# A chunked delta-rule scan moved from VectorE to TensorE and ScalarE, with the row norms behind the last filter taps

## The reference, cut to what the change touches

The program is a two-layer network. Only the attention of layer 0 is touched.

## Time and profile before

| | |
|---|---|
| time, median of 3 runs | 1895.71 us (1893.21 to 1897.57) |
| the profiled execution's own time | 1888.8 us |
| its span | 1887.0 us |
| TensorE matmul busy | 1651.2 us, 88% |
| VectorE busy | 1015.0 us, 54% |
| ScalarE busy | 543.3 us, 29% |
| GpSimd busy | 731.7 us, 39% |
| filter taps (L383), VectorE | 480 operations, 362.6 us, 820 ns each |

### The profile page before, as it was taken

One profiled execution on the slowest core, in us unless ns is written; L12 is line 12 of the kernel. 1 busy time (PEld: TensorE's weight loads), 2 busy tenths in 40 slices (PEclk: granted clock), 3 DMA queues, 4 the chain that ended last, 5 costly groups with the idle time before them and its releaser, 6 DMA issues. The chain is left out here.

```text
span 1887.0 us, 22830 instructions
## 1 busy us (share of the span) xinstructions
PE 1651.2 (88%) x8588; PEld 1106.1 (59%) x8588; DVE 1015.0 (54%) x2271; ACT 543.3 (29%) x1180; POOL 731.7 (39%) x883
## 2 busy tenths in 40 slices
PE   4389988897989898987449999999999999999997
PEld 2265746565666656574327666677576655666664
DVE  3788898989898998884631101111113333434431
ACT  3261616162533526131211122111212222222221
POOL 1238585766666675831032333432332111011100
PEclk9689899999999899979669999999999999999999
DMA  3110110111111111100422233331331000000000
GB/s 110 28 30 15 26 43 15 51 24 29 45 29 46 28 34 23 41 13 23 145 89 41 63 81 84 89 80 27 84 56 12 1 23 23 23 23 23 12 12 11
DMA packets 108317, 77.98 MB, mean 41 GB/s; under 512 B 57384, under 2 KB 101424, under 8 KB 108208
## 3 DMA queue, kind: packets, MB, share of 16 engines
q1 hardware_dynamic: 95920, 59.74, 11.2%
q0 software_dynamic: 12288, 16.79, 5.3%
HBM read 51.34 MB, written 25.17 MB: 41 GB/s over the span
## 5 line engine op out<-in xcount | busy, mean ns | idle before, releaser
L383 DVE SCALAR_TENSOR_TENSOR a_firT<-a_v_ch,a_fir_lw,a_firT 128x511 f32<-128x511 f32 (+14 forms) x480 | 362.6, 820 | 0.0
L1546 DVE TENSOR_SCALAR ex_ye<-ps,gT 128x256 f32<-128x256 f32 x64 | 30.9, 483 | 389.8 <-PE ps L1911 389.8
L1911 PE MATMUL ps<-ex_w,ex_mid 128*128 128x256 f32 x1024 | 224.0, 379 | 0.0
L1898 PE MATMUL ps<-ex_gx,ex_w 128*128 128x512 f32 x512 | 222.3, 594 | 0.0
L1911 PEld LDWEIGHTS ps<-ex_w,ex_mid 128*128 128x128 f32 x1024 | 193.9, 190 | 29.8 <-issue 4.3
L1731 POOL DMA_INDIRECT acc_dram<-ex_ye,idxT x64 | 100.2, 1566 | 278.6 <-DVE ex_ye L1546 278.4
L1794 ACT ACTIVATE ex_mid<-ps 128x512 f32<-128x512 f32 x128 | 76.4, 597 | 381.6 <-PE ps L1898 381.6
L1898 PEld LDWEIGHTS ps<-ex_gx,ex_w 128*128 128x128 f32 x512 | 97.4, 191 | 118.5 <-issue 118.2
L718 POOL TENSOR_TENSOR a_prod<-a_Yp,a_spare 128x126 f32<-128x126 f32 (+22 forms) x217 | 119.5, 551 | 110.0 <-DMA a_Yp<-y_dram 94.4
L1112 PE MATMUL ps<-a_firT,a_w_f 128*128 128x512 f32 x256 | 125.6, 614 | 20.3 <-DVE a_firT L383 20.3
L720 POOL TENSOR_TENSOR a_spare<-a_spare,a_prod 128x126 f32<-128x126 f32 (+22 forms) x217 | 114.4, 527 | 17.0
(11 more groups left out here) (279 smaller groups left out, 2981.0 us busy)
## 6 DMA issues: line engine op xcount, KB each, us to landing
ex_w<-in_L_ffn_w SPq DMA_DIRECT2D x16, 1024.0 KB, 8.9
a_xa<-in_L_attn_hidden_states SPq DMA_DIRECT2D x8, 512.0 KB, 4.1
a_xr<-in_L_attn_hidden_states SPq DMA_DIRECT2D x8, 512.0 KB, 4.7
a_Yp<-y_dram SPq DMA_DIRECT2D x16, 256.0 KB, 3.8
acc_dram<-a_xr SPq DMA_DIRECT2D x8, 512.0 KB, 2.9
xn_dram<-a_gxn SPq DMA_DIRECT2D x8, 512.0 KB, 3.2
l_xw<-acc_dram SPq DMA_DIRECT2D x8, 512.0 KB, 3.9
out<-l_xw SPq DMA_DIRECT2D x8, 512.0 KB, 2.9
```

The source lines that it names most:

```text
L383: nc.vector.scalar_tensor_tensor(out[:, kind, c, s:], v, w[:, c, n - 1 - s:n - s], out[:, kind, c, s:], ALU.mult, ALU.add).then_inc(fir_st ...
L1898: ins = mm(ps[:, up_bank(e, half, f), :], w1[j][:, c, f * P:(f + 1) * P], gx[j][:, c, half * 512:(half + 1) * 512], start=c == 0, stop=c = ...
L1911: ins = mm(dn_slot(n), mid[half][:, f, (n % 4) * CAP:(n % 4 + 1) * CAP], w2[j][:, f, :], start=f == 0, stop=f == FB - 1)
```

```diff
 NFIR = 2 * (TAPS_S + TAPS_L)
-FIR_EARLY = 20
+FIR_EARLY = 24
+FIR_JOIN = 15
 NSOLVE = 3 + 2 * 31
...
 T11 = spare[0:64].rearrange("p (n c) -> p n c", c=64)
-w_tok = [sb(f"w_tok{j}", [P, D]) for j in range(2)]
-nwT = [sb(f"nwT{t}", [P, DB, P]) for t in range(NT)]
+nwT = sb("nwT", [P, NT, DB, P])
 uadj = sb("uadj", [P, NT, D])
-S = [sb("S", [P, DB, P]), w_tok[1][:].rearrange("p (a c) -> p a c", a=DB)]
+S = sb("S", [P, 2, DB, P])
 d_tok = sb("d_tok", [P, NT, D])
...
 
+w_tok = hidT[:, 0:2, :].rearrange("p j (k d) -> p (j k) d", k=2)
 mixa = [hidT[:, j, :].rearrange("p (k d) -> p k d", k=2) for j in range(2)]
...
         nc.vector.tensor_tensor(prob[:, :, r * E:(r + 1) * E], g_ex[:], spread(g_den[:], 2, E), ALU.mult).then_inc(prob_done, 1)
-    def scan_u(d, t):
-        dve.wait_ge(ws_ps, d * 3 + t)
-        dve.wait_ge(u_in, d * 4 + 4)
-        nc.vector.tensor_tensor(uadj[:, t, :], bank(0, 0, D), uadj[:, t, :], ALU.add).then_inc(u_ready, 1)
-    def scan(d, t):
-        if t < NT - 1:
-            dve.wait_ge(s_ps, d * 3 + t + 1)
-            nc.vector.tensor_tensor(S[t % 2][:], bank(6, 0, D).rearrange("p (a c) -> p a c", a=DB), same_head, ALU.mult).then_inc(s_ready, 1)
-        dve.wait_ge(o_ps, d * 4 + t + 1)
-        nc.vector.tensor_tensor(by_head(d_tok[:, t, :]), by_head(bank(1, 0, D)),
-                                spread(rs[d % 2][:, t, H:2 * H], 2, DK), ALU.mult).then_inc(d_ready, 1)
 
     def solve_first():
...
             kq_sums(b, 0)
+            kq_sums(b, 1)
             conv(b, 5)
-            kq_sums(b, 1)
         if e is not None:
             o_norm(e, 0)
+        if b is not None:
+            scales(b)
+        if e is not None:
             o_sums(e, 1)
+        rest_of(4)
+        if e is not None:
+            o_norm(e, 1)
+        if b is not None:
+            masked_loc(b, 0)
+        rest_of(4)
+        if e is not None:
+            add_out(e, 0)
+        if b is not None:
+            masked_loc(b, 1)
         rest_of(3)
-        if b is not None:
-            scales(b)
-        if e is not None:
-            o_norm(e, 1)
-        if b is not None:
-            masked_loc(b, 0)
-        rest_of(8)
-        if e is not None:
-            add_out(e, 0)
-        rest_of(10)
         if e is not None:
...
             route_stats(e)
-        if b is not None:
-            masked_loc(b, 1)
         if b is not None and b + 1 < B:
...
     def main(b, d, e, nxt):
-        k = [0]
-        def more(n):
-            if b is not None:
-                fir(b, k[0], k[0] + n)
-                k[0] += n
-        at = [FIR_EARLY + 25]
-        def last(n):
-            fir(d, at[0], min(at[0] + n, NFIR))
-            at[0] += n
-        if d is not None:
-            scan(d, 0)
-            last(5)
-            scan_u(d, 1)
-            last(5)
-            scan(d, 1)
-            last(5)
-            scan_u(d, 2)
-            last(3)
-            scan(d, 2)
-            last(5)
-            scan_u(d, 3)
+        if d is not None:
+            fir(d, FIR_EARLY + FIR_JOIN, NFIR)
         if e is not None:
...
             norm_rows(nxt)
-        if d is not None:
-            scan(d, 3)
         if b == 0:
             solve_first()
-        more(FIR_EARLY)
+        if b is not None:
+            fir(b, 0, FIR_EARLY)
         if e is not None:
...
 
-    def kq_pow(b, p):
+    def k_pow(b, p):
         pool.wait_ge(ss_ready, b * 6 + 3 * p + 3)
-        pool.tensor_tensor(rs[b % 2][:, 2 * p:2 * p + 2, :], ss[:, 16 * p:16 * p + 16].rearrange("p (t h) -> p t h", t=2),
-                           mhalf[:, 0:16].rearrange("p (t h) -> p t h", t=2), ALU.pow).then_inc(rs_ready, 1)
+        pool.tensor_tensor(rs[b % 2][:, 2 * p:2 * p + 2, 0:H], ss[:, 16 * p:16 * p + 16].rearrange("p (t h) -> p t h", t=2)[:, :, 0:H],
+                           mhalf[:, 0:8].rearrange("p (t h) -> p t h", t=2), ALU.pow).then_inc(rs_ready, 1)
+    def q_pow(b):
+        pool.tensor_tensor(rs[b % 2][:, :, H:2 * H], ss[:].rearrange("p (t h) -> p t h", t=NT)[:, :, H:2 * H],
+                           mhalf[:, 0:16].rearrange("p (t h) -> p t h", t=NT), ALU.pow).then_inc(rs_ready, 1)
 
     def route_pow(e):
...
 
-    def uw_out(d, t):
-        uw = by_head(bank(6 + t % 2))
-        act.wait_ge(uw_ps, d * 4 + t + 1)
-        if t >= 2:
-            act.wait_ge(wT_ps, d * 4 + t - 1)
-        nc.scalar.activation(by_head(w_tok[t % 2][:]), uw[:, :, DK:2 * DK], ACT.Copy).then_inc(w_ready, 1)
-        nc.scalar.activation(by_head(uadj[:, t, :]), uw[:, :, 0:DK], ACT.Copy).then_inc(u_in, 1)
-    def wT_out(d, t):
-        act.wait_ge(wT_ps, d * 4 + t + 1)
-        nc.scalar.activation(nwT[t][:].rearrange("p a c -> p (a c)"), bank(6 + t % 2, 0, D), ACT.Copy).then_inc(wT_ready, 1)
+    def w_out(d, g, e):
+        act.wait_ge(w_ps, d * 2 + g + 1)
+        if e is not None:
+            act.wait_ge(mix_ready, e * 8 + 8)
+        nc.scalar.activation(w_tok[:, 2 * g:2 * g + 2, :], bank(6 + g).rearrange("p (t c) -> p t c", t=2), ACT.Copy).then_inc(w_ready, 1)
+    def wT_out(d, g):
+        act.wait_ge(wT_ps, d * 2 + g + 1)
+        nc.scalar.activation(nwT[:, 2 * g:2 * g + 2, :, :].rearrange("p t a c -> p (t a c)"), bank(6 + g), ACT.Copy).then_inc(wT_ready, 1)
+    def u_out(d, t):
+        act.wait_ge(u_ps, d * 4 + t + 1)
+        nc.scalar.activation(uadj[:, t, :], bank(0 if t else 7, 0, D), ACT.Copy).then_inc(u_ready, 1)
+    def s_out(d, t):
+        act.wait_ge(s_ps, d * 3 + t + 1)
+        for a in range(2):
+            q = slice(64 * a, 64 * a + 64)
+            ins = nc.scalar.activation(S[q, t % 2, :, 64 * a:64 * a + 64], ps[q, 6, 0:D].rearrange("p (a c) -> p a c", a=DB)[:, :, 64 * a:64 * a + 64], ACT.Copy)
+        ins.then_inc(s_ready, 1)
+    def d_out(d, t, e):
+        act.wait_ge(o_ps, d * 4 + t + 1)
+        if t == 0:
+            act.wait_ge(rs_ready, d * 3 + 3)
+            if e is not None:
+                act.wait_ge(mixb_ready, e * 8 + 8)
+        for h in range(H):
+            at = h * DK
+            ins = nc.scalar.activation(d_tok[:, t, at:at + DK], bank(1, at, at + DK), ACT.Copy, scale=rs[d % 2][:, t, H + h:H + h + 1])
+        ins.then_inc(d_ready, 1)
+    def dT_out(d, t):
+        act.wait_ge(dT_ps, d * 4 + t + 1)
+        nc.scalar.activation(dT[:, :, t * P:(t + 1) * P], bank(7, (t % 2) * D, (t % 2 + 1) * D).rearrange("p (a c) -> p a c", a=DB),
+                             ACT.Copy).then_inc(dT_ready, 1)
 
     def out_squares(e, p):
...
         if d is not None:
-            uw_out(d, 0)
-            uw_out(d, 1)
+            w_out(d, 0, e)
+            w_out(d, 1, e)
         if e is not None:
...
             oT_out(e, 3)
-        if d is not None:
-            uw_out(d, 2)
-            uw_out(d, 3)
-            wT_out(d, 2)
-            wT_out(d, 3)
 
     def main(b, d, e, nxt):
         if d is not None:
-            for t in range(NT):
-                act.wait_ge(dT_ps, d * 4 + t + 1)
-                nc.scalar.activation(dT[:, :, t * P:(t + 1) * P], bank(7, (t % 2) * D, (t % 2 + 1) * D).rearrange("p (a c) -> p a c", a=DB),
-                                     ACT.Copy).then_inc(dT_ready, 1)
-            if e is not None:
-                route_out(e)
+            u_out(d, 0)
+            s_out(d, 0)
+            d_out(d, 0, e)
+            u_out(d, 1)
+            s_out(d, 1)
+            d_out(d, 1, e)
+            u_out(d, 2)
+            dT_out(d, 0)
+            s_out(d, 2)
+            d_out(d, 2, e)
+            u_out(d, 3)
+            dT_out(d, 1)
+            d_out(d, 3, e)
+            dT_out(d, 2)
+            dT_out(d, 3)
+        if e is not None:
+            route_out(e)
+        if d is not None:
             for m in range(4):
...
                 nc.scalar.activation(hidT[:, m, :], bank(2 + m), ACT.Gelu, bias=b_f1[:, m:m + 1]).then_inc(hid_ready, 1)
-        elif e is not None:
-            route_out(e)
 
     def route_out(e):
...
 
-    def u_w(d, t):
-        if t == 0:
+    def w_of(d, g):
+        if g == 0:
             pe.wait_ge(t64_ready, 2 * d + 2)
             pe.wait_ge(vk_ready, d * 8 + 8)
-        if t >= 2:
-            pe.wait_ge(wT_ready, d * 4 + t - 1)
-        for h in range(H):
-            ins = mm(bank(6 + t % 2, h * P, (h + 1) * P), TT[:, t * H + h, 0:P], vk[:, t, h, :, :].rearrange("p k c -> p (k c)"), start=True, stop=True)
-        ins.then_inc(uw_ps, 1)
-    def w_T(d, t):
-        pe.wait_ge(w_ready, d * 4 + t + 1)
-        pe.wait_ge(u_in, d * 4 + t + 1)
-        for hb in range(DB):
-            ins = nc.tensor.transpose(bank(6 + t % 2, hb * P, (hb + 1) * P), w_tok[t % 2][:, hb * P:(hb + 1) * P], eye)
+        for t in (2 * g, 2 * g + 1):
+            for h in range(H):
+                at = t % 2 * D + h * DK
+                ins = mm(bank(6 + g, at, at + DK), TT[:, t * H + h, 0:P], vk[:, t, h, 1, :], start=True, stop=True)
+        ins.then_inc(w_ps, 1)
+    def w_T(d, g):
+        pe.wait_ge(w_ready, d * 2 + g + 1)
+        for t in (2 * g, 2 * g + 1):
```

(204 more changed lines are left out.)

2 lines of the change are left out of this document (removed).

## The result

The changed kernel takes 1911.66 us (median of 4 runs, 1909.89 to 1916.99). The kernel before took 1895.18 us (median of 4 runs). The ratio is 1.0091, with a 95% interval of 1.0068 to 1.0114: slower by 16.5 us, where 34 us faster was forecast. The profiled execution of the changed kernel took 1916.99 us (span 1915.2 us), the slowest of its four, so its trace shows the loss somewhat larger than the medians do.

The account below looks back on a forecast made before the run. VectorE's chain, busy for 90% of a 102 us round, was taken as the bound, TensorE close behind. Savings of 3.3 + 1.3 + 0.4 = 5.0 us a round, taken as 4.3 over eight rounds, gave 34 us: 1862 us, range 1845 to 1884.

Parts of the forecast that it names:

- ten small operations and two waits: VectorE's attention round: three sums of u, three states, four scaled outputs, 3.3 us; waits for last output, 1.27, and logits, 0.46.
- The new order in `join`: Earlier order in `join`: expected to give TensorE back its 3.77 us wait for VectorE's residual sums each round.
- the sum of 5.0 us a round: VectorE's saving in an attention round: 3.3 for operations, 1.3 for the last output's wait, 0.4 for the logits' wait.
- no loss while VectorE sets the round: TensorE in `main`: waiting about 4 us for the router's rows, behind the taps, costs nothing while VectorE bounds the round.
- Eight equal rounds of 4.3 us: Eight rounds with a scan: 4.3 us each, 34 us in all, cut from up to 40 us for fewer taps in `join`.
- The rival that was named: Scan's serial product-copy chain and late router transposes make TensorE the bound: 1.5 us lost a round, 1908 us; slower: 0.08.

## Why the prediction was wrong: VectorE's saving came, and a 1.4 us delay ahead of TensorE's products cost more than all of it

The main cause of the measured 16.5 us (1911.7 us instead of 1895.2 us): the change moved VectorE's last convolution of v behind the second sum of squares. That makes the silu of v on ScalarE 1.4 us late, TensorE waits 1.85 us for it instead of 0.46 us, TensorE's clock falls during that wait or within 1.3 us behind it, and in three of six full rounds (a round is the time from one gate's logits to the next, about 103 us before) it then stays at its lower level for 13.7 to 17.1 us, through the narrow products for w, which are one half of the old joint products for u and w. With nothing but that one convolution put back in its old place, the changed kernel took 1879.1 us instead of 1911.7 us, which is 0.7% faster than the kernel before instead of 0.9% slower.

TensorE's timeline shows it. The changed kernel, in the round of 106.8 us:

```profile
533.99 1.30 PE L1052 MATMUL ps<-const,a_v_ch 128*128 128x128 f32 x8 [1.85 <-ACT a_v_ch L752]
535.22 2.08 PE L1071 MATMUL ps<-a_q_ch,a_k_ch 64*128 64x128 f32 x16
537.23 7.09 PE L1083 MATMUL ps<-a_vk,a_TT 128*128 128x64 f32 x32
544.25 2.08 PE L1071 MATMUL ps<-a_k_ch 64*128 64x128 f32 x16
```

With the convolution in its old place, the same four steps:

```profile
514.12 1.09 PE L1052 MATMUL ps<-const,a_v_ch 128*128 128x128 f32 x8 [0.40 <-ACT a_v_ch L752]
515.14 1.16 PE L1071 MATMUL ps<-a_q_ch,a_k_ch 64*128 64x128 f32 x16
516.24 3.79 PE L1083 MATMUL ps<-a_vk,a_TT 128*128 128x64 f32 x32
519.95 1.16 PE L1071 MATMUL ps<-a_k_ch 64*128 64x128 f32 x16
```

The bracket is the wait ahead of the row and what ended it. From the transposes of v to the next Gram block is 10.26 us in the first and 5.83 us in the second, for the same matmuls. The clock column of the changed kernel over this stretch (start:end, length, the engines' busy time, clock, DMA) says why:

```profile
526.00:533.00 7.00, 5.24 (x80) 4.85 (x80) 6.86 (x10) 4.36 (x11) 6.55 (x6) 1.00 0.01 2
533.00:540.00 7.00, 6.01 (x37) 5.46 (x38) 6.71 (x17) 4.68 (x13) 5.60 (x5) 0.62 0.00 0
540.00:547.00 7.00, 7.00 (x41) 6.66 (x41) 2.46 (x4) 1.21 (x3) 0.00 (x0) 0.50 0.00 0
547.00:554.00 7.00, 7.00 (x44) 5.42 (x43) 3.18 (x6) 4.44 (x14) 0.00 (x0) 0.90 0.26 40
```

The clock was at 2.4 GHz through the wait, fell to 1.2 GHz at 534.7 us, 0.7 us after the wait had ended, and stayed there for 13.7 us although TensorE was busy without a pause all that time. VectorE, for its part, did 2.46 and 3.18 us of work in the two later windows: it had become the one that waits. In the example of the Trainium skill's page "TensorE: Matmul & The Clock Gate" (section "HAM oscillation — how this bites in real kernels"), waits for DMA of about 3 to 5 us ahead of each burst of matmuls make every burst start at the slow clock. The trace agrees in kind, with 0.62 and 0.50 behind the wait, but not in size: a wait of 1.85 us came ahead of it here.

Point by point:

- **VectorE bounds a round, and taking ten small operations and two waits off it is worth about 4.3 to 5.0 us.** Nearly right where no long stretch at the lower clock comes: 99.0 us in one round of the changed kernel (101.2 us in the other) and 98.4 us with the convolution put back, against 102.9 and 102.8 us before, so 3.9 and 4.4 us. With the w and u products made two heads at a time, which takes 3.2 us off TensorE, the round is still 98.5 us, so TensorE's own work does not set it.
- **The new order in `join` was taken as a pure gain.** This is the step that failed: the sum of 5.0 us a round puts the new order's cost at nothing, without a reason. What it names as the order's effect, that TensorE gets its wait of 3.77 us for the residual sums back, did come. But the same reordering moves the convolution of v behind the second sum of squares, and with that move taken back alone the changed kernel is 32.5 us faster. The forecast looked for what the new order makes earlier and not for what it makes later.
- **A wait of TensorE is "no loss while VectorE sets the round".** This overlap is the other half of the same failed step, as TensorE's clock was left out of it. It held for the wait for the router's rows (expected at 4 us a round, measured at up to 2.1 us, 7.5 us in five waits). It did not hold for the wait for v, behind which the clock stayed low: the six full rounds spent 119 us at the lower level instead of 68 us, and the rounds of 106.8, 109.9 and 115.8 us are those with 21, 27 and 34 us of it. In such a round TensorE and not VectorE sets the length: it is busy for 98.7 of 106.8 us, VectorE for 90.9 us.
- **The split of u and w was no term of the sum.** One call of 128 columns takes 0.22 us and one of 64 columns 0.21 us, so 16 extra calls are about 3.2 us more TensorE work a round. The Trainium skill's page "TensorE: Matmul & The Clock Gate" (section "LDWEIGHTS (loading the stationary operand)") has the load time depend on the stationary operand's columns alone. The trace agrees, as the load takes 192 ns (median) for the wide products of the kernel before and for the narrow u products of the changed one; the size differs, as the page's formula gives 107 ns for 128 columns. In the kernel before, where TensorE had slack, the same split changed nothing (1895.7 against 1895.2 us). In the changed kernel TensorE had 5.5 us of idle time left in a good round instead of 13.3 us, and the w products stood in the slow stretch, where they took 7.1 us instead of 3.8 us. Making them wide for w alone won 28 us, about twice the work that it saves. The wait and the narrow calls behind it were both needed for the loss: taking away the extra wait gave back 32.5 us, taking away the narrow calls for w 28 us, and either is more than the 16.5 us.
- **Eight equal rounds of 4.3 us.** This term was mis-sized as well: even with the convolution put back, only 15.5 us of the forecast 34 us are there. In its trace the five rounds after the first full one win 4.4, 4.5, 5.8, 5.5 and 8.6 us, 28.8 us in all; the first full round loses 4.2 us and the last one 9.1 us. In both TensorE waits about 8 us for the matrix of GpSimd's solve, which now comes later, and its lower-clock time in the last is 34 us instead of 24 us.
- **The rival that was named** (the serial chain of product and ScalarE copy, with 1908 us) came close to the measured time with the wrong reason: among the scan's products and copies TensorE waited 0.6 us a round for ScalarE, no more.

The solve lost its slack. In the round of 99.0 us it ends 1.0 us ahead of the next round, in the same round of the kernel before (102.9 us) 10.4 us ahead: the round is 3.9 us shorter, the solve starts 0.7 us later in it and takes 4.8 us longer. In the rounds with a long slow stretch it starts later still, by 14.6 us in the longest. GpSimd's steps are slower, by the page before and after (last columns: busy us, mean ns of one):

```profile
L718 POOL TENSOR_TENSOR a_prod<-a_Yp,a_spare 128x126 f32<-128x126 f32 (+22 forms) x217 | 119.5, 551 | 110.0 <-DMA a_Yp<-y_dram 94.4
```

```profile
L687 POOL TENSOR_TENSOR a_prod<-a_Yp,a_spare 128x126 f32<-128x126 f32 (+22 forms) x217 | 135.4, 624 | 140.5 <-DMA a_Yp<-y_dram 125.0
```

A solve has 31 such steps and 31 that add up their products; as a whole it goes from 39.9 to 45.0 us (medians of seven) where VectorE's taps run beside it without a break. In one solve of the changed kernel, the same step beside the taps and 2 us after the last of them:

```profile
472.68 0.77 POOL L687 TENSOR_TENSOR a_prod<-a_Yp,a_spare 128x126 f32<-128x126 f32 x1
...
478.51 0.47 POOL L687 TENSOR_TENSOR a_prod<-a_Yp,a_spare 128x126 f32<-128x126 f32 x1
```

Over the whole trace the solve's operations on 120 to 136 columns take 0.76 us beside taps and 0.48 us with none beside them (medians; 0.76 and 0.47 us in the kernel before). The Trainium skill's page "SBUF — State Buffer" (section "SBUF: two separate sides") tells of a port pair that VectorE operations with two inputs in SBUF and GpSimd operations that read SBUF lock against each other. The taps and the solve's operations are such operations, and the trace agrees with 0.76 against 0.48 us; that it is this port is argued and not tested here. The late solve is not the main cause: with its matrix made early enough that 20.1 us of waits fell to 5.2 us, the changed kernel still took 1915.8 us (though that order added waits of 0.8 to 1.2 us for ScalarE behind the transposes of v), and with the convolution put back the 32.5 us were won while 15.8 us of waits for the matrix stayed.

What stays open is what decides between a short and a long stretch at the lower clock. With the solve cut by five steps the changed kernel kept both its wait for v and its narrow products, and yet its profiled run had no stretch over 6.8 us in the full rounds; it took 1892.3 us, 19 us less than the changed kernel, and its times spread from 1882 to 1906 us. So the wait for v can lead to a long stretch and does not always, and the solve has a part in it that these runs do not explain. In the changed kernel itself the rounds of 101.2 and 99.0 us wait 1.85 and 1.51 us for v: there the clock fell within 0.4 us of the end of the wait and rose after 3.4 us, while in the rounds of 106.8 and 109.9 us it fell 0.7 and 1.2 us after the end and stayed low for 13.7 us. In the longest round, 115.8 us, the stretch of 20.5 us begins 5 us ahead of the transposes of v, behind a wait of 1.8 us for another ScalarE copy, so the wait for v did not start it; with the convolution put back this round takes 107.8 us.

## What to carry to other kernels

When a change reorders an engine's work, list what it makes later as well as what it makes earlier, and look first at the engine that waits for the later items: taking back a delay of 1.4 us a round ahead of TensorE's products won 32.5 us here. Compare rounds that do the same work one by one: lengths that vary with the clock column (99.0 us with 10 us at the lower level, 109.9 us with 27 us) show a kernel that has become dependent on TensorE, and the wait just ahead of the fall is the first to try to take away. Splitting a float32 product along its columns saves next to nothing per call at these sizes (0.21 us for 64 columns, 0.22 us for 128), so twice the calls take TensorE nearly twice the time.

## What the runs showed that was not expected

- The clock can stay at its lower level for 13.7 us while TensorE is busy all the time: 7.00 of 7.00 us busy at a granted clock of 0.50.
- A float32 call with a 128x128 stationary operand takes 0.21 us for 64 columns and 0.22 us for 128 at a granted clock of 1.00.
- VectorE's long taps and GpSimd's solve slow each other. In the changed kernel a tap starts every 0.79 us beside the solve and every 0.65 us without it (medians), and a solve's operation on 120 to 136 columns takes 0.76 us beside taps and 0.48 us without them.
